# Expert outputs scattered straight to token order, with dense loads in the combine

### What is the reference?

```python
# layer 0: one expert per token, capacity C = ceil(1.25 * 3125 / 8) = 489
one_hot = jax.nn.one_hot(idx, E)
pos = (jnp.cumsum(one_hot, axis=0) * one_hot).sum(-1).astype(jnp.int32) - 1
kept = pos < C
buf = jnp.zeros((E, C, D)).at[idx, jnp.where(kept, pos, C)].set(x, mode='drop')
hmid = jax.nn.relu(jnp.einsum('ecd,edf->ecf', buf, w1) + b1[:, None, :])
ybuf = jnp.einsum('ecf,efd->ecd', hmid, w2) + b2[:, None, :]
y = ybuf[idx, jnp.minimum(pos, C - 1)] * (prb * kept)[:, None]
y = jnp.nan_to_num(y, nan=0.0, posinf=10000.0, neginf=-10000.0)
# layer 1: the two best experts per token, no capacity
for e in range(E):
    h = jax.nn.gelu(xf @ W1[e] + b1[e], approximate=False)
    out = out + w_dense[:, e:e + 1] * (h @ W2[e] + b2[e])
# both: x = x + y
```

### What was edited?

1. The rows that `route` scatters are 264 columns wide instead of 256. Column 256 holds the row's destination in token order (tile, lane, pick). `route` of layer 1 scatters the 25 tiles of the first pick, waits for them, adds one to the column and scatters the 25 of the second.
2. `prepare` fills blank rows with the places of 512 spare output rows in that column, and fills the first 3125 rows of the layer 0 output buffer with zeros by 25 more DMAs.
3. In `experts` ScalarE copies the column out of the loaded rows to integers (`hold`), and later copies those to the tile that the DMA reads (`aim`). POOL sends each chunk's 256 output rows with two indirect DMAs to their tokens' places; the ScalarE store is gone, and POOL's loop over chunks is unrolled. The odd quarters of the first weights' low halves move from POOL to VectorE.
4. `combine` loads the output rows in token order with five plain DMAs, three on the SP queue and two on ScalarE's, in place of POOL's gathers.

```diff
@@ -47,6 +47,7 @@
...
 XJW = 264
+RW = 264
 
@@ -127,8 +128,8 @@
...
 
-            self.xn_all = sb("x_normed", [128, T + 1, D])
-            self.xn = self.xn_all[0:P, 0:T, :]
+            self.xn_all = sb("x_normed", [128, T + 1, RW])
+            self.xn = self.xn_all[0:P, 0:T, 0:D]
             if layer == 0:
@@ -156,7 +157,6 @@
...
         self.slots = sb("slots", [128, 2, T], I32)
-        self.back = sb("slots_back", [128, 2, T], I32)
         self.gate = sb("gates", [P, 2, T])
@@ -173,10 +173,9 @@
...
 
-        self.buf = [nc.dram_tensor("rows0_d", [X * ROW0 + CH + 128 * T, D], F32).ap(),
-                    nc.dram_tensor("rows1_d", [NCH * CH + CH + 2 * 128 * T, D], F32).ap()]
-        self.ybuf = [nc.dram_tensor("y0_d", [X * ROW0, D], F32).ap(),
-                     nc.dram_tensor("y1_d", [NCH * CH, D], F32).ap()]
+        self.buf = [nc.dram_tensor("rows0_d", [X * ROW0 + CH + 128 * T, RW], F32).ap(),
+                    nc.dram_tensor("rows1_d", [NCH * CH + CH + 2 * 128 * T, RW], F32).ap()]
+        self.yt = [nc.dram_tensor(f"y{i}_d", [2 * N + ZR * 128, D], F32).ap() for i in range(2)]
 
@@ -254,8 +253,9 @@
...
         tix, ends_at, ended = sb("tile_ix", [128, ETP]), sb("bin_ends_at", [T - 1, 1]), sb("bin_ended", [T - 1, ETP])
+        to_i, blank_row = sb("to_i", [128, ZR], I32), sb("blank_row", [1, ET])
         iota_i, tix_i = sb("iota_i", [128, 128], I32), sb("tix_i", [128, ETP], I32)
-        zero = sb("zero_rows", [128, ZR * D])
+        zero = sb("zero_rows", [128, ZR * RW])
 
@@ -266,7 +266,7 @@
...
 
-        IOTAS = 13
+        IOTAS = 17
         x_in, edges_in, w_in = sem("x_in"), sem("edges_in"), sem("w_in")
@@ -297,8 +297,11 @@
...
                         sp.dma_start(buf[r:r + m, :].rearrange("(p t) c -> p (t c)", p=128),
-                                     zero[:, 0:m // 128 * D]).then_inc(zeroed, 16)
+                                     zero[:, 0:m // 128 * RW]).then_inc(zeroed, 16)
                         fills += 1
+                for r in range(0, N, P):
+                    sp.dma_start(k.yt[0][r:r + P, :], k.x_all[:, T, :]).then_inc(zeroed, 16)
+                    fills += 1
 
@@ -327,11 +330,14 @@
...
                 ch.mark(g.memset(zero[:, :], 0.0))
+                ch.mark(g.memset(blank_row[:, :], 0.0))
                 ch.link(g.memset(k.ones[:, :], 1.0))
...
                 ch.mark(g.memset(k.xn_all[:, T, :], 0.0))
+                ch.mark(g.memset(k.xn_all[0:96, 0:T, D:RW], 0.0))
                 ch.mark(g.iota(iota_i[:, :], pattern=[[1, 128]], base=0, channel_multiplier=0))
+                ch.mark(g.iota(to_i[:, :], pattern=[[1, ZR]], base=2 * N, channel_multiplier=ZR))
                 ch.mark(g.iota(tix_i[:, :], pattern=[[1, ETP]], base=0, channel_multiplier=0))
@@ -340,6 +346,7 @@
...
                 ch.mark(g.tensor_copy(k.iota[:, :], iota_i[:, :]))
+                ch.mark(g.tensor_copy(zero[:, :].rearrange("p (t c) -> p t c", c=RW)[:, :, D], to_i[:, :]))
                 ch.link(g.tensor_copy(tix[:, :], tix_i[:, :]))
@@ -514,10 +521,10 @@
...
                     for i in range(4):
-                        nc.tensor.matmul(pS[i][:, 0:ET], k.ones[0:1, :], zero[0:1, 0:ET], start=start, stop=stop)
+                        nc.tensor.matmul(pS[i][:, 0:ET], k.ones[0:1, :], blank_row[:, :], start=start, stop=stop)
                     for i in range(KD):
-                        nc.tensor.matmul(pg[i][:, 0:D + 1], k.ones[0:1, :], zero[0:1, 0:D + 1], start=start, stop=stop)
-                    return nc.tensor.matmul(psr[0:1, 0:D], k.ones[0:1, 0:1], zero[0:1, 0:D], start=start, stop=stop)
+                        nc.tensor.matmul(pg[i][:, 0:D + 1], k.ones[0:1, :], blank_row[:, 0:D + 1], start=start, stop=stop)
+                    return nc.tensor.matmul(psr[0:1, 0:D], k.ones[0:1, 0:1], blank_row[:, 0:D], start=start, stop=stop)
 
@@ -1162,7 +1169,8 @@
...
         cx, cix, cix_i = sb("cx", [1, NCH + 2]), sb("cix", [1, NCH + 2]), sb("cix_i", [1, NCH + 2], I32)
-        rev_i, node_i = sb("rev_i", [P, T, X], I32), sb("node_i", [P, T], I32)
+        rev_i, node_i, id_i = sb("rev_i", [P, T, X], I32), sb("node_i", [P, T], I32), sb("id_i", [P, T], I32)
+        ids = k.xn_all[0:P, 0:T, D]
         pT, pL, pC, pN = [ps(f"p_T{i}") for i in range(2)], ps("p_L"), ps("p_cum"), ps("p_tot")
@@ -1187,11 +1195,15 @@
...
                        channel_multiplier=1).then_inc(iotas, 1)
-                g.memset(k.back[:, 0:picks, :], 0).then_inc(iotas, 1)
+                g.iota(id_i[:, :], pattern=[[P * picks, T]], base=0, channel_multiplier=picks).then_inc(iotas, 1)
                 g.iota(cix_i[:, :], pattern=[[1, NCH + 2]], base=0, channel_multiplier=0).then_inc(iotas, 1)
                 g.wait_ge(slots_ready, 1)
-                for t in range(T):
-                    for i in range(picks):
+                for i in range(picks):
+                    if i:
+                        g.wait_ge(scattered, 16 * T)
+                        g.tensor_scalar(ids, ids, 1.0, None, ALU.add).then_inc(iotas, 1)
+                        g.wait_ge(iotas, 6)
+                    for t in range(T):
                         g.indirect_dma_start(
@@ -1263,6 +1275,7 @@
...
                 ch.mark(v.tensor_copy(node[:, :], node_i[:, :]))
+                ch.mark(v.tensor_copy(ids, id_i[:, :]))
                 ch.mark(v.tensor_copy(cix[:, :], cix_i[:, :]))
@@ -1302,7 +1315,6 @@
...
                     ch.link(v.scalar_tensor_tensor(mx[1][:, :], pos[:, :], float(CAP0 - 1), at[1][:, :], ALU.min, ALU.add))
-                    ch.mark(v.tensor_copy(k.back[0:P, 0, :], mx[1][:, :]))
 
@@ -1325,7 +1337,6 @@
...
                         ch.link(v.tensor_reduce(pos[:, :], tmp[:, :, :], AX.X, ALU.add))
-                        ch.mark(v.tensor_copy(k.back[0:P, i, :], pos[:, :]))
                         ch.link(v.tensor_copy(k.slots[0:P, i, :], pos[:, :]))
@@ -1341,7 +1352,7 @@
...
     act = (ACT.Relu, ACT.Gelu)[layer]
-    buf, ybuf = k.buf[layer], k.ybuf[layer]
+    buf, yt = k.buf[layer], k.yt[layer]
     aw, ab = a[f"f{layer}_w"], a[f"f{layer}_b"]
@@ -1358,16 +1369,18 @@
...
         bias_y = [sb(f"bias_down{h}", [128, D]) for h in range(2)]
-        rows = [sb(f"rows{h}", [128, nt, D]) for h in range(2)]
+        rows = [sb(f"rows{h}", [128, nt, RW]) for h in range(2)]
         x_hi = [sb(f"x_hi{h}", [128, KD, CH], F32R) for h in range(2)]
...
         y = [sb(f"out_rows{h}", [128, nt, D]) for h in range(2)]
+        held, to = ([k.slots[:, i, h * nt:(h + 1) * nt] for h in range(2)] for i in range(2))
         warm = k.lnt[:, 0, 0:1]
...
         w_hi, w_lo = ([sem(f"w{p + 1}_{s}") for p in range(2)] for s in ("hi", "lo"))
+        w_lo_v, ids_held, to_ready = sem("w1_lo_odd"), sem("ids_held"), sem("to_ready")
         rows_in, bias_u_in, bias_y_in, y_out = ([sem(f"{s}{h}") for h in range(2)]
@@ -1409,18 +1422,22 @@
...
                 sp.wait_ge(turned, 1)
+                sp.wait_ge(ids_held, 1)
                 load_rows(2, 0)
-                sp.wait_ge(w_lo[0], Q)
+                sp.wait_ge(w_lo[0], Q // 2)
+                sp.wait_ge(w_lo_v, Q // 2)
                 load_w(0, e2, 0)
...
                         sp.wait_ge(turned, n + 2)
+                        sp.wait_ge(ids_held, n + 2)
                         load_rows(n + 3, other)
...
                         load_w(1, e2, h)
-                        sp.wait_ge(w_lo[0], (n + 2) * Q)
+                        sp.wait_ge(w_lo[0], (n + 2) * Q // 2)
+                        sp.wait_ge(w_lo_v, (n + 2) * Q // 2)
                         load_w(0, e3, other)
@@ -1434,16 +1451,8 @@
...
             def _(s):
-                for h in range(2):
-                    s.sem_inc(y_out[h], 16)
-
                 def high(p, slot, q):
                     s.activation(part(hi[p][slot][:, :], p, q), part(raw[p][slot], p, q), ACT.Copy).then_inc(w_hi[p], 1)
-
-                def store(n, h):
-                    s.wait_ge(biased, 2 + n + 1)
-                    s.dma_start(ybuf[bass.ds(n * CH, CH), :].rearrange("(t p) c -> p t c", p=128),
-                                y[h][:, :, :]).then_inc(y_out[h], 16)
 
@@ -1469,16 +1478,34 @@
...
                     high(0, 0, q)
+                def hold(h, loads):
+                    s.wait_ge(rows_in[h], loads * 16)
+                    s.activation(held[h], rows[h][:, :, D], ACT.Copy).then_inc(ids_held, 1)
+
+                def aim(n, h, sent):
+                    if sent is not None:
+                        s.wait_ge(y_out[h], sent * 16 * nt)
+                    s.wait_ge(ids_held, n + 1)
+                    s.activation(to[h], held[h], ACT.Copy).then_inc(to_ready, 1)
+
+                def target(n, h, sent, loads):
+                    aim(n, h, sent)
+                    s.wait_ge(to_ready, n + 1)
+                    hold(h, loads)
+
+                hold(0, 1)
+                hold(1, 1)
                 step(-1, 1, None)
-                with s.Fori(0, chunks // 2 - 1) as r:
```

(81 more changed lines are left out.)

### What does the profiler show before the change?

One profiled execution on the slowest core, in us unless ns is written; L12 is line 12 of the kernel. 1 busy time (PEld: TensorE's weight loads), 2 busy tenths in 40 slices (PEclk: granted clock), 3 DMA queues, 4 the chain that ended last, 5 costly groups with the idle time before them and its releaser, 6 DMA issues. The chain is left out here.

```text
span 2576.1 us, 41311 instructions
## 1 busy us (share of the span) xinstructions
PE 1869.8 (73%) x9788; PEld 1492.7 (58%) x9788; DVE 1514.3 (59%) x3384; ACT 967.7 (38%) x2260; POOL 1642.2 (64%) x1586
## 2 busy tenths in 40 slices
PE   1699777777777982999075777777776509999980
PEld 0588543433444882999064555555554409999980
DVE  8999565555555231665765555576677406666653
ACT  0688300000000331665332554544443206666640
POOL 1677677777776004887522776777664168888866
PEclk9999798788776985999577888888888559999995
DMA  8211133333335002665101333333334136666644
GB/s 315 67 48 46 55 105 105 105 105 105 105 104 96 1 0 102 234 240 181 52 21 37 109 103 95 100 108 99 94 94 65 48 115 237 228 251 226 250 150 140
DMA packets 128972, 305.42 MB, mean 119 GB/s; under 512 B 34338, under 2 KB 79226, under 8 KB 116267
## 3 DMA queue, kind: packets, MB, share of 16 engines
q0 software_dynamic: 52736, 130.85, 18.5%
q1 hardware_dynamic: 59680, 157.15, 17.1%
q10 hardware_dynamic: 16520, 17.01, 2.0%
HBM read 252.05 MB, written 46.46 MB: 116 GB/s over the span
## 5 line engine op out<-in xcount | busy, mean ns | idle before, releaser
L823 POOL DMA_INDIRECT edge_rows<-xj_d,gather_idx x416 | 396.0, 952 | 167.1 <-issue 115.8
L591 POOL DMA_INDIRECT edge_rows<-xn_d,gather_idx x416 | 393.8, 947 | 138.1 <-issue 124.8
L763 PE MATMUL p_part<-edge_rows,one_hot 128*125 128x256 f32 x832 | 326.6, 503 | 135.9 <-DVE node_sums L680 67.0
L1487 POOL TENSOR_TENSOR w_lo_e<-w_raw_early,w_hi_e 128x512 fp32r<-128x512 f32 x288 | 367.5, 1298 | 53.4 <-ACT w_hi_e L1441 51.4
L1020 PE MATMUL p_part<-edge_rows,one_hot 128*125 128x256 f32 x832 | 274.8, 456 | 136.2 <-DVE one_hot L892 102.8
L763 PEld LDWEIGHTS p_part<-edge_rows,one_hot 128*125 128x125 f32 x832 | 160.6, 230 | 289.7 <-DVE one_hot L634 169.9
L1020 PEld LDWEIGHTS p_part<-edge_rows,one_hot 128*125 128x125 f32 x832 | 161.5, 214 | 230.7 <-DVE one_hot L892 205.5
L680 DVE TENSOR_TENSOR node_sums<-node_sums,p_part 125x256 f32 x416 | 174.9, 420 | 196.9 <-PE p_part L763 194.3
L350 POOL DMA_INDIRECT edges_d<-w_raw_early,edge_pos x175 | 168.0, 960 | 119.2 <-DVE edge_pos L440 62.3
L1522 DVE CAST h_hi_e<-p_H_e 128x512 fp32r<-128x512 f32 x192 | 132.8, 691 | 188.5 <-ACT p_H_e L1458 188.5
L1458 ACT ACTIVATE p_H_e<-p_H_e,bias_up_e 128x256 f32<-128x256 f32 x384 | 156.0, 446 | 202.7 <-PE p_H_e L1559 117.0
(11 more groups left out here) (320 smaller groups left out, 4208.1 us busy)
## 6 DMA issues: line engine op xcount, KB each, us to landing
w_raw_early<-in_f_w SPq DMA_DIRECT2D x74, 1024.0 KB, 7.1
w_raw_e<-in_f_w SPq DMA_DIRECT2D x24, 1024.0 KB, 5.3
rows_e<-rows_d SPq DMA_DIRECT2D x50, 256.0 KB, 4.4
rows_d<-zero_rows SPq DMA_DIRECT2D x24, 512.0 KB, 10.4
y_d<-out_rows_e ACTq DMA_DIRECT2D x48, 256.0 KB, 8.3
edge_rows<-xn_d,gather_idx POOLq DMA_INDIRECT x416, 2.7
edge_rows<-xj_d,gather_idx POOLq DMA_INDIRECT x416, 2.8
bias_down_e<-in_f_b SPq DMA_DIRECT2D x48, 128.0 KB, 6.3
```

Of the source, the lines that this page charges most:

```text
L591: g.indirect_dma_start(out=rows[:, s, :], out_offset=None, in_=k.xn_d, in_offset=bass.IndirectOffsetOnAxis(ap=idx[:, s // QT, s % QT:s % Q ...
L763: nc.tensor.matmul(part[s % 4][0:P, 0:D], hot[:, s, :], rows[:, s, 0:D], start=True, stop=True).then_inc(summed, 1)
L823: g.indirect_dma_start(out=rows[:, s, :], out_offset=None, in_=k.xj_d, in_offset=bass.IndirectOffsetOnAxis(ap=idx[:, s // QT, s % QT:s % Q ...
L1487: g.tensor_tensor(part(lo[p][slot][:, :], p, q), part(raw[p][slot], p, q), part(hi[p][slot][:, :], p, q).bitcast(F32), ALU.subtract).then_ ...
```

### How long did it take before?

| | value |
|---|---|
| median of 3 | 2576.84 us |
| profiled execution, own time / span | 2578.02 us / 2576.1 us |
| PE, DVE, POOL, ACT busy | 1869.8, 1514.3, 1642.2, 967.7 us |
| granted TensorE clock, mean | 0.838 |
| L1487 POOL, low half of 128x512 weights | x288 and x96, mean 1298 and 1297 ns |
| L1441 ACT, high half of 128x512 weights | x288 and x96, mean 634 and 636 ns |
| L1643 POOL, gathers of `combine` | x75, mean 1037 ns, 77.8 us busy |
| L1195 POOL, scatters of `route` | x75, mean 961 ns, 22.2 us idle for issue |
| L1195, issue to landing | median 2.4 us |
| busiest 64 us slices, all DMA | 315, 251, 250 GB/s |

### What did the forecast say?

The prediction took POOL's serial gathers to bound the last combine, and TensorE the expert stretch. Its terms, -29.5 - 4.4 + 3.0 + 3.3 + 2.0 = -25.6 us, gave 2551 us, range 2539 to 2565.

### Did it help?

Run time went up by 1.9%.

The changed kernel takes 2625.08 us (median of 4, 2624.05 to 2626.06) against 2575.65 us for the kernel before: a ratio of 1.019, 95% interval 1.0173 to 1.0208. It is 49 us slower, where 25.6 us less had been forecast. The profiled execution has a span of 2623.4 us, 47.3 us above the 2576.1 us of before.

What follows compares the result with a forecast made beforehand.

Steps and rivals of the forecast that it cites:

- The last combine shrinks by 29.5 us: Last combine: five dense loads replace POOL's 50 gathers, VectorE becomes the limit at about 36 us instead of 65.5.
- The first combine gains 4.4 us: First combine: VectorE was already nearly the limit; only its 4.45 us gap before the second group goes, 4.4 us less.
- The fills end near 80 us: `prepare`: fills grow from 57.2 to about 80 us, before the first store at 84.9; 2 us charged with longer constants.
- TensorE keeps its pace in the expert stages: Expert stretch: POOL trades two subtractions per chunk for two scatter issues, its load stays equal, so 0 us.
- Each expert stage drains 1.5 us longer: End of both expert stages: the last chunk drains by two scatters, 1.5 us more, twice.
- The second route pays 3.3 us for two passes: Second routing stage: drain the first 25 scatters, add one to the indices before the rest, 3.3 us more.
- The way to a slower kernel that was named: Expert chunks and `prepare`: weight halves 0.7 us late in 48 chunks, fills 10 us past 84.9; about 2592 us, slower 0.04.
- The drain: End of each expert stage: two scatters for the last chunk cost 1.5 us more, twice.
- The bandwidth: Last combine's loads: 6.4 MB at the busiest slices' 250 to 300 GB/s needs 21 to 26 us.

### Why the prediction missed

**The main cause.** The plain DMAs that replace the gathers, and the 25 new zero fills, span 125 partitions. The trace shows for such transfers what five of the sixteen DMA engines would give: a DMA share of 0.33 and 124 GB/s through the last combine's loads. With the loads alone read over 128 partitions the kernel took 2582.5 us instead of 2625.1, with the fills alone over 128 partitions 2609.1 us, and with both 2569.8 us, below the 2577.3 us of the kernel before, timed again beside them. So the shape of these transfers accounts for 55.3 us, more than the whole 49 us by which the change made the kernel slower. From the forecast of 2551 us the measured time is 74 us away; most of the rest beyond the 55.3 us lies in the expert stages and in `attend`, below. The page "DMA: Bandwidth & Descriptors" of the Trainium skill (section "Why a DMA increments its semaphore by 16 and not by 1") says that the number of engines is the largest one up to 16 that divides the slowest dimension of both access patterns. For 125 that gives 5. The trace agrees with that rule: a share of 0.33 at 125 partitions, where 5 of 16 would be 0.31, and 1.03 at 128.

Point by point, in the order of the forecast:

- *The last combine shrinks by 29.5 us, since 6.4 MB move at 250 to 300 GB/s and VectorE becomes the limit.* This is the step that failed. The rate was borrowed from slices of transfers over 128 partitions; the loads got 117 GB/s and landed after 54.6 us, so VectorE ended 59.3 us into the stage instead of the 36 us forecast, and the stage grew by 6.4 us. The sum also put the output stores at nothing. They too span 125 partitions, and the span ended 19.7 us after VectorE instead of 7.1 us before; without this the stage would have shrunk by 6.2 us even at 117 GB/s. With the loads alone over 128 partitions the stage went from 72.6 us before to 44.6 us, which is 28.0 us less and looks like the forecast, but in part by luck. With loads and fills over 128 partitions VectorE's first tile came 9.7 us after the start, where about 10 had been said; its steps took 0.46 us instead of 0.51, so it ended after 32.7 us, 3.3 us sooner than forecast, and the stores cost 4.6 us more than before (11.7 us against 7.1).
- *The first combine gains 4.4 us.* It lost 1.4 us for the same reason: ScalarE's first tile was ready to scale 12.2 us after the start (1258.5 against 1246.3). Over 128 partitions the stretch fell from 84.0 us to 78.4 us, 5.6 us less.
- *The fills end near 80 us, just ahead of the first store behind them, so 2 us.* Mis-sized by the same rate. They ended at 102.6 us, that store left 18.5 us later, and the first stage grew by 14.7 us; 13.0 of these went away with fills over 128 partitions. The step read a queue with 21 us to spare, and filled it at the rate of other transfers.
- *TensorE keeps its pace in the expert stages, 0 us.* Nearly: 367.3 of 370 us busy after, 368.4 before. From the first row load to the last bias add layer 1 took 380.8 us instead of 377.9, and layer 0 took 194.8 instead of 192.8. With plain stores put back these stay at 380.3 and 194.5 us, so the scatters are not the cause; which other part of the change is was not tried.
- *Each expert stage drains 1.5 us longer.* Mis-sized. From the start of the last bias add to the next stage it was 10.9 us instead of 4.1 us in layer 1 and 8.2 us instead of 4.1 us in layer 0, so the two together drained 10.9 us longer instead of 3. With plain stores put back it was 3.4 us in both. The cost could have been read from the kernel before: its second route issued its last scatter at 2112.88, and the next stage's first load left at 2121.51, 8.6 us later, though a scatter lands in 2.4 us.

```profile
2112.88 0.96 POOL L1195 DMA_INDIRECT rows_d<-x_normed,slots  x1 [0.30 <-issue]
2121.51 0.90 SPq L1386 DMA_DIRECT2D rows_e<-rows_d  x2
...
2499.41 0.69 DVE L1531 TENSOR_TENSOR out_rows_e<-p_Y_e,bias_down_e 128x512 f32<-128x512 f32 x1 [4.31 <-PE p_Y_e L1559]
```

- *The second route pays 3.3 us for two passes.* It paid 2.2 us.
- *The way to a slower kernel that was named: the weight halves come late in every chunk, and the fills slip 10 us past the first store behind them.* The first did not happen at that size: 4.9 us in the two expert stages and not 34. The second did, at 18.5 us.
- *Not foreseen:* the stretch from `project` to the second route took 748.9 us instead of 742.1, 748.2 to 748.9 in every kernel with scatters in the expert stages, and 740.0 us without them. The time goes in the body of `attend`: its 416 gathers span 567.5 us against 561.3 before and 560.5 with plain stores. POOL's total wait for indices grows from 51.3 to 56.9 us. In the first 260 us it has five steps of more than 3 us from one gather to the next, at intervals of 44 us, where the kernel before has three. In the stretch of about 105 us in which these gathers begin, the granted clock was 0.78 instead of 0.82. Which of these is cause and which effect was not tried and stays open. So does what fills the 3 to 6 us between the last scatter's landing and the next stage.

Two terms that look alike were wrong in different ways. The drain was a size. The bandwidth was a step: a rate taken from the busiest slices was given to transfers of another shape, while the store of the same shape at the end of the kernel before ran at 117 GB/s with a share of 0.32.

### What carries over to other kernels?

Before a rate goes into a sum, find a transfer of the same shape in the trace and take its rate; the DMA share beside the GB/s tells whether more engines could help. Where a tile has 125 rows, load 128 and ignore three: here that cost 2.4% more bytes and tripled the rate of the loads. When a wait in front of some stores goes, count the stores: they may now end the stage. A stage boundary behind POOL's indirect DMAs costs more than a landing, so price it by the gap from the last such issue to the next stage's first instruction.

### What did the runs show of the hardware?

- Transfers over 125 partitions ran at 117 to 133 GB/s with a DMA share of 0.32 to 0.33; with 128 partitions the same loads ran at 378 to 381 GB/s with a share of 1.03. Two queues at once gave 124 GB/s, one queue of stores 117 and 133.
- The stage behind POOL's scatters began 5.5 us after the last issue where a stage had 32 of them and 8.2 us where it had 64, with landings of 2.4 us in both; in the routes of the kernel before it was 6.6 us behind 25 and 8.6 us behind 50. Behind a plain store on ScalarE's queue it was 2.6 us.
- Exchanging 32 scatters in one stage, and ScalarE's index step with them, for plain stores changed the pace of unchanged gathers in a later one by 1.2% (567.5 against 560.5 us).
